# Graph network, layer 0: the softmax scaling moves from VectorE to ScalarE, the gate into V's weights, and the weighted values one step later

## The edit

V's columns of the weights and of the bias are multiplied once by the gate, ahead of the node stage. In an edge step, ScalarE multiplies the exponentials by the reciprocal of their sum (`attn`), one activation for each half; VectorE does this no more. `prec` and `attn` get two slots. VectorE's weighted values (`msgA`) are formed for group `back(5)` where it was `back(4)`, TensorE aggregates group `back(6)` where it was `back(5)`, and VectorE adds to the accumulator for `back(7)` where it was `back(6)`. `msgP` stays at `back(4)` with its wait.

```diff
-        prec = sb("prec", [P, GJ])
-        attn = sb("attn", [P, GJ, NH0])
+        prec = sb("prec", [P, 2, GJ])
+        attn = sb("attn", [P, 2, GJ, NH0])
...
+                w = st.back(5)
+                if w.real():
+                    act.wait_ge(s("prec"), w.n + 1)
+                    if not w.first(2):
+                        act.wait_ge(s("msgA_ready"), w.n - 1)
+                    r = w.slot(2)
+                    for j in range(GJ):
+                        ins = act.activation(attn[:, r, j, :], pe_[:, r, j, :], ACT.Copy, scale=prec[:, r, j:j + 1])
+                    ins.then_inc(s("attn"), 1)
                 e = st.back(4)
...
                         act.wait_ge(s("attn"), e.n - 1)
+                        act.wait_ge(s("prec"), e.n - 1)
...
+            dve.wait_ge(s("w_in"), 16 * 19)
+            link(dve.tensor_scalar(wqkv[:, :, H:2 * H], wqkv[:, :, H:2 * H], gate_bc[:, 0:1], None, ALU.mult))
+            link(dve.tensor_scalar(bqkv[:, H:2 * H], bqkv[:, H:2 * H], gate_bc[:, 0:1], None, ALU.mult))
...
-                a, b, c = st.back(3), st.back(4), st.back(6)
+                a, b, c = st.back(3), st.back(4), st.back(7)
...
                     if not b.first(2):
                         dve.wait_ge(s("agg0_ready"), nb - 1)
                     dve.tensor_tensor(msgP[:, rb, :, :], recB[:, b.slot(8), :, 0:H], kvx_g(b)[:, :, 2 * H:3 * H],
                                       ALU.mult).then_inc(s("msgP_ready"), 1)
...
                     dve.wait_ge(s("exp0"), nb + 1)
-                    dve.reciprocal(prec[:, :], psum_[:, rb, :]).then_inc(s("prec"), 1)
+                    if not b.first(2):
+                        dve.wait_ge(s("attn"), nb - 1)
+                    dve.reciprocal(prec[:, rb, :], psum_[:, rb, :]).then_inc(s("prec"), 1)
...
-                if b.real():
-                    dve.wait_ge(s("prec"), nb + 1)
-                    dve.scalar_tensor_tensor(attn[:, :, :], pe_[:, rb, :, :], gate_bc[:, 0:1],
-                                             prec[:, :].unsqueeze(2).to_broadcast([P, GJ, NH0]),
-                                             ALU.mult, ALU.mult).then_inc(s("attn"), 1)
-                if b.real():
-                    dve.wait_ge(s("attn"), nb + 1)
-                    dve.tensor_tensor(heads(msgA[:, rb, :, :]), heads(v_b),
-                                      attn[:, :, :].unsqueeze(3).to_broadcast([P, GJ, NH0, HD0]),
+                d = st.back(5)
+                if d.real():
+                    rd = d.slot(2)
+                    dve.wait_ge(s("attn"), d.n + 1)
+                    if not d.first(2):
+                        dve.wait_ge(s("agg0_ready"), d.n - 1)
+                    dve.tensor_tensor(heads(msgA[:, rd, :, :]), heads(kvx_g(d)[:, :, H:2 * H]),
+                                      attn[:, rd, :, :].unsqueeze(3).to_broadcast([P, GJ, NH0, HD0]),
                                       ALU.mult).then_inc(s("msgA_ready"), 1)
...
+            pe.wait_ge(s("nmr"), 2)
...
-                c = st.back(5)
+                c = st.back(6)
                 if c.real():
```

More of the change, by code:

```diff
@@ L1091, in layer0 @@
                     rb, nb = b.slot(2), b.n
-                    v_b = kvx_g(b)[:, :, H:2 * H]
                     if not b.first(2):
@@ L1098, in layer0 @@
                 if st.u == 0:
-                    tiles[6] = tiles_of(DVE, st.k, 6)
+                    tiles[7] = tiles_of(DVE, st.k, 7)
                 if a.real():
@@ L1104, in layer0 @@
                     dve.wait_ge(s("exp0"), nb + 1)
-                    dve.reciprocal(prec[:, :], psum_[:, rb, :]).then_inc(s("prec"), 1)
+                    if not b.first(2):
+                        dve.wait_ge(s("attn"), nb - 1)
+                    dve.reciprocal(prec[:, rb, :], psum_[:, rb, :]).then_inc(s("prec"), 1)
                 if c.real():
-                    acc = tile(acc0, tiles[6][st.u])
+                    acc = tile(acc0, tiles[7][st.u])
                     if not b.real():
```

## The computation

```python
xn = layernorm(x) * ln_w + ln_b
w_phys = (silu(rbf @ w1 + b1) @ w2 + b2) * cutoff[:, None]
msg_phys = xn[col] * w_phys
Q, K, V = (xn @ wq + bq, xn @ wk + bk, xn @ wv + bv)      # each reshaped to (n, NH, HD)
q_e, k_e, v_e = (Q[row], K[col], V[col])
scores = sum(q_e * k_e, axis=-1) / sqrt(HD) * cutoff[:, None]
attn = softmax(scores, axis=1)                            # over the heads of one edge
msg_attn = (attn[..., None] * v_e).reshape(-1, H)
aggr = segment_sum(msg_phys + gate * msg_attn, row, num_segments=n)
return x + aggr @ wo + bo
```

## Where the time went without the edit

| | |
|---|---|
| median of 3 runs | 2720.44 us (2711.72 to 2721.38) |
| the profiled execution | 2722.03 us, its span 2720.2 us |
| busy share of the span | PE 75%, DVE 67%, ACT 55%, POOL 54% |
| 1000 to 1200 us (inside layer 0) | PE 175.16, DVE 180.00, ACT 151.44, POOL 120.17 us busy; granted clock 0.97; DMA share 0.86, 286 GB/s |
| L1088, once a step | 232 times, from 893.8 to 1714.4 us |

### Profiler output for the unedited kernel

The page is one execution under the profiler, slowest core; times in us unless marked ns, Lnnn a source line. Parts: engine busy times, 40 slices in busy tenths (PEclk is TensorE's granted clock), DMA queues, the critical chain, the costliest instruction groups (busy, mean ns, idle before and its releaser), DMA issues.

```text
span 2720.2 us, 44452 instructions
## 1 busy us (share of the span) xinstructions
PE 2028.7 (75%) x9758; PEld 1453.6 (53%) x9759; DVE 1811.0 (67%) x4310; ACT 1487.9 (55%) x5321; POOL 1463.7 (54%) x1468
## 2 busy tenths in 40 slices
PE   1958787788785788888888889845667677777664
PEld 0546666566664566776767667622444344444442
DVE  6662222222225689898989988765778777778787
ACT  2224444444443677777777777445555555555551
POOL 3626555555566655665555655144555555555550
PEclk9979898898997899999999999977989988888897
DMA  7332222232221888888888885032333333333311
GB/s 209 133 146 105 104 94 103 92 105 94 101 101 62 296 284 275 291 295 291 281 288 286 288 278 158 10 96 79 88 92 92 91 86 90 85 94 88 85 49 48
DMA packets 162160, 403.34 MB, mean 148 GB/s; under 512 B 46887, under 2 KB 59099, under 8 KB 162108
## 3 DMA queue, kind: packets, MB, share of 16 engines
q0 software_dynamic: 79360, 276.09, 31.7%
q1 hardware_dynamic: 82748, 126.67, 14.4%
HBM read 343.89 MB, written 84.72 MB: 158 GB/s over the span
## 4 chain that ended last, share of the span: by engine, by line
PE 34%; DVE 27%; issue 16%; another core or an unknown queue 12%; DMA 4%; DVEq 3%; ACT 2%; POOL 2%; SPq 1%; POOLq 0%; ACTq 0%
PE ps L1407 12%; DVE gmx L1259 6%; PE ps L1440 4%; PE ps L1443 4%; PE ps L1455 4%; DVE arena L1291 3%; PE ps L1393 2%; DVE sc L1102 2%; DVE arena L1088 2%; PE ps L1565 2%; DMA arena<-sorted_edges 2%; DVE work L1111 1%; PE ps L1326 1%; DVEq L333 1%
## 5 line engine op out<-in xcount | busy, mean ns | idle before, releaser
L638 POOL DMA_INDIRECT arena<-node_row,idxC x464 | 466.5, 1005 | 389.5 <-DVE arena L1291 247.5
L569 POOL DMA_INDIRECT sorted_edges<-work,idxA x416 | 417.0, 1002 | 323.5 <-issue 323.2
L1407 PE MATMUL ps<-w_sb,arena 128*128 128x256 f32 x1664 | 430.3, 415 | 128.6 <-DVE work L1048 128.1
L1048 DVE TENSOR_TENSOR work<-ps,b_bc 128x512 f32<-128x512 f32 x208 | 142.0, 690 | 487.4 <-PE ps L1407 236.1
L1407 PEld LDWEIGHTS ps<-w_sb,arena 128*128 128x128 f32 x1664 | 334.7, 207 | 219.6 <-DVE work L1048 125.8
L593 POOL DMA_INDIRECT arena<-node_kvx,idxB x232 | 240.6, 1037 | 174.7 <-issue 67.2
L593 POOL DMA_INDIRECT work<-node_kvx,idxB x232 | 244.2, 1053 | 159.6 <-issue 63.0
L1537 PE MATMUL ps<-work,minus_b 128*128 128x512 bf16 x464 | 202.6, 437 | 165.7 <-DVE gmx L1259 156.1
L708 ACT ACTIVATE work<-work 128x256 f32<-128x256 f32 x416 | 184.7, 499 | 258.6 <-DVE work L1048 225.7
L1259 DVE TENSOR_REDUCE gmx<-ps 128x4 f32<-128x1024 f32 x232 | 282.8, 1219 | 47.2 <-remote 27.3
L1440 PE MATMUL ps<-arena,work 128*128 128x256 f32 x928 | 257.4, 401 | 69.9 <-issue 43.6
(11 more groups left out here) (194 smaller groups left out, 3959.9 us busy)
## 6 DMA issues: line engine op xcount, KB each, us to landing
arena<-sorted_edges SPq DMA_DIRECT2D x232, 260.0 KB
work<-sorted_rows SPq DMA_DIRECT2D x58, 256.0 KB
arena<-in_edge_attr SPq DMA_DIRECT2D x25, 512.0 KB
node_kvx<-arena SPq DMA_DIRECT2D x24, 384.0 KB, 2.3
arena<-node_row,idxC POOLq DMA_INDIRECT x464
sorted_edges<-work,idxA POOLq DMA_INDIRECT x416
sorted_edges<-arena SPq DMA_DIRECT2D x25, 260.0 KB
sorted_edges<-arena SPq DMA_DIRECT2D x1, 6240.0 KB
```

Source lines behind the costliest of these rows:

```text
L569: pool.indirect_dma_start(rec_dram[:, :], bass.IndirectOffsetOnAxis(ap=idxA[:, st.slot(8), c:c + 1], axis=0), recA[:, st.slot(8), c, :], N ...
L638: pool.indirect_dma_start(row1_g[:, st.slot(16), j, :], None, row1_dram[:, :], bass.IndirectOffsetOnAxis(ap=idxC[:, batch(st).slot(4), st. ...
L1407: ins = pe.matmul(ps[:, 5 + t, half * H:(half + 1) * H], hidT[:, r, m, half, t * P:(t + 1) * P], w2_sb[:, m, :], start=m == 0, stop=m == 1)
```

## A guess before measuring

VectorE paces layer 0's 232 steps at 3.19 us; a closed chain of waits would add 0.37 to 0.45 us each, 86 to 104 us, plus 15 us at turns: 101 to 119 us slower, 2830 us, range 2780 to 2875.

## On the chip

New time over old: 1.0594, so slower.

The changed kernel takes 2884.58 us (median of 10 runs, 2872.22 to 2895.23), the kernel before 2720.91 us on the same chip (10 runs): a ratio of 1.0594, 95% interval 1.0568 to 1.062, slower. It lies above the range of the prediction. The profiled execution of the changed kernel has a span of 2877.8 us, 157.6 us more than before.

What follows compares the result with a forecast made beforehand.

Steps and rivals of the forecast that it cites:

- The main cause of the loss: Layer 0's two-slot message ring: its write waits for an aggregation now needing weighted values from the step just before.
- VectorE sets the pace before: Layer 0's 232 edge steps: inside a turn VectorE's instructions stand back to back, 3.19 us a step.
- The scaling taken off VectorE is worth 0.26 us a step: Layer 0's softmax scaling leaves VectorE: 0.26 us a step, 60 us over 232 steps, if nothing else binds.
- ScalarE's two activations cost little: Layer 0's edge steps: ScalarE gets two small activations but waits in each step, so this alone costs little.
- Which chain closes: Each layer 0 step: weighted values, TensorE's second aggregation product, message write, weighted values again; 3.56 us without hand-overs, against 3.19.
- the way over the weighted values: Layer 0 step: 2.32 us from message write to weighted values' end, plus 1.24 us of TensorE's product, together 3.56 us.
- two hand-overs of 0.04 us: Between VectorE and TensorE in the closed chain: estimated 0.04 us each, raising the loss from 0.37 to 0.45 us a step.
- The case in which that write never waits: Aggregation finishes during VectorE's next query-key product; VectorE's 0.26 us come through until ScalarE limits, about 2690 us; faster 0.06.
- the per-step term: Layer 0's closed chain against the 3.19 us step: 0.45 us more with hand-overs, 104 us over 232 steps.
- The turn's boundary: Each of 29 turns: TensorE's 1.88 us stall before the first aggregation product costs 0.5 us more, 15 us.

## Afterwards

### Why the prediction was wrong in size

The forecast was 2830 us, 2780 to 2875, slower, because the delayed aggregation would close a chain of waits in each step. It came to 2884.58 us: slower as forecast, and by a closed chain of waits as forecast, but through another chain than the one that was priced, and about 55 us more than the likeliest case. (A step is one group of 256 edges; eight steps make a turn of the loop.)

**The main cause of the loss.** VectorE may write `msgP` of a group only when TensorE has aggregated the group two before, since `msgP` has two slots. The change moves that aggregation one step later and leaves the write of `msgP` where it was, so the step's `msgP` waits for an aggregation that itself waits for VectorE instructions of the step just before. With four slots for `msgP` and everything else of the change kept, the kernel took 2679.97 us against 2680.64 us for the kernel before on that chip (0.9999, 0.9972 to 1.0026): the loss of 5.94% vanished. With the delay alone and nothing else of the change, the ratio was 1.0666 (1.0624 to 1.0708).

**VectorE sets the pace before: right.** Within a turn its instructions stood back to back, and the commonest distance between two writes of `msgP` was 3.13 us (80 of 231).

**The scaling taken off VectorE is worth 0.26 us a step: right as an amount, and worth nothing here.** With four slots of `msgP` the commonest step is 2.86 us, 0.27 us less than before. It does not reach the end: other steps of that run grew, and the time was the same as before. VectorE's waits ahead of the softmax's maximum and reciprocal, which use ScalarE's results, rose from 7.0 to 33.3 us there (950 to 1580 us), and the DMA share was 0.89; whether ScalarE or the transfers are the next limit was not tested.

**ScalarE's two activations cost little: right.** They take 0.49 us a step (busy time of the pair), but ScalarE waited anyway, and the delay alone without them gave the same 3.82 us step. This holds behind the closed chain; with four slots of `msgP`, where the chain is gone, ScalarE is busy for 174.26 of 200 us (151.44 before the change).

**Which chain closes: the step that failed.** The forecast took the way over the weighted values: from the start of the `msgP` write to the end of the `msgA` write, then the second aggregation product, 3.56 us and two hand-overs of 0.04 us, 3.64 us in all. The hand-overs were an estimate that no row of the kernel before showed. That loop is there, and taken alone (four PSUM banks for the sums, the rest of the change kept) it is 3.50 us: 2.27 us on VectorE, 1.13 us of products and hand-overs of 0.06 and 0.04 us. With it alone the kernel took 2808.66 us, 1.048 of the kernel before. But the moved aggregation has a second condition, its PSUM bank. With two banks its first product waits for the accumulator add of the group two before, and the change puts that add, too, into the step just ahead. This loop is longer, because both products stand in it. In the changed kernel it reads: 1.28 us from the `msgP` write to the add (1230.81 to 1232.09), 0.51 us to the first product's weight loads (1232.60), 0.76 us to the second's (1233.36), 1.27 us until VectorE writes `msgP` again (1234.63), 3.82 us together. The case in which that write never waits did not occur: in the trace 202 of its 232 waited for the second product, 208.3 us in all.

**The size, then.** The commonest step grew from 3.13 to 3.83 us, 0.70 us instead of the forecast's 0.45 us (3.64 less 3.19). Over 231 distances that is 162 us, where 104 us were forecast: the per-step term was about 58 us too small. What the stretch holds beyond 231 such steps went from 98.0 to 93.7 us, 4 us less, which leaves the 157.4 us seen in the trace.

**The turn's boundary: right in direction, too small, and offset by a term left at nothing.** The boundary was expected to hurt more in the closed chain, by 0.5 us a turn, 15 us. Sorted by their place in the turn, the two distances at the boundary held 48.6 us above the commonest step before and 84.6 us after: 36 us more, 1.2 us a turn. TensorE stood idle for 1.69 us there in one of the turns looked at and for 2.09 us in the step behind. But the other six distances of a turn held 49.4 us before and only 9.1 us after. The forecast had no term for these 40 us of other waits, which went as the step grew; that the two nearly cancel is luck. One of the waits that fell is ScalarE's for edge rows' transfers, from 39.8 us (950 to 1580 us, before) to 5.0 us (after); how much of the 40 us it makes up is not shown.

The Trainium skill, page "Perfetto Trace Analysis", section "Optimization Strategy", says that the same gap repeating on the engine that should be saturated can mean too few buffers in SBUF or PSUM. The traces agree on both counts: in the changed kernel the gap of 0.87 us ahead of the `msgP` write repeats step by step; two more SBUF slots of `msgP` take it away, and two more PSUM banks take the step from 3.83 to 3.50 us.

### What to carry to other kernels

When a stage of a software pipeline is moved one step later, go through every ring that it releases and every one that it waits for, and count for each the steps between release and reuse: what had one step of slack with two slots has none afterwards. Sum every loop that closes by this, and take the longest; here two closed at once, 3.50 us over the message slots alone and 3.83 us with the accumulator's banks, and costing only the first gave 0.45 of the 0.70 us that each step lost. Give the ring more slots (two more removed the whole loss here); delaying the producer that fills it as well is another way, which no run tried. See first whether another limit lies just under the one that is removed.

### What the runs showed of the hardware

TensorE's products ran slowly behind some turns. In the changed kernel, after idle times of 1.69 and 2.09 us in consecutive steps, the four products of L1458 took 1.91 us where they take 1.03 us:

```profile
1218.57 1.13 PE L1455 MATMUL ps<-arena,work 128*128 128x256 f32 x4 [1.69 <-issue]
...
1223.73 1.50 PE L1455 MATMUL ps<-arena,work 128*128 128x256 f32 x4 [2.09 <-DVE work L1126]
1225.03 1.91 PE L1458 MATMUL ps<-arena,work 128*128 128x256 f32 x4
```

The granted clock (the column before the DMA share, GB/s last) was 0.50 there, the lower level of 1.2 GHz, and 1.00 a few microseconds later:

```profile
1225.30:1226.20 0.90, 0.90 (x3) 0.72 (x3) 0.00 (x0) 0.87 (x4) 0.82 (x1) 0.50 0.00 0
...
1228.90:1239.00 10.10, 8.54 (x40) 7.12 (x41) 7.49 (x18) 8.43 (x42) 4.99 (x5) 1.00 0.78 260
```

The Trainium skill, page "TensorE: Matmul & The Clock Gate", section "Part 1: The HAM clock gate", says that TensorE's default state is throttled and that activity releases it; these rows agree, with 0.50 behind the two idle times and 1.00 again behind the products that followed. The lower clock explains little of the loss: 20 of the 232 groups of L1458 were slow in the changed kernel and 14 of 232 of the same products before, 15 and 10 us above 1.03 us a group in all.
